# A fused four-layer kernel: TensorE's order of work over a pair, front in pieces among product steps or front and products each in one piece

### What does this kernel compute?

```python
x = x + x @ W0.T + 0.5 * (x @ lora_A[pick]) @ lora_B.T          # L0: low rank of 32, picked per block
x = x + einsum('bct,bcd->bdt', x, w1[condition])                # L1: 64x64 over the tokens, picked per block
x = x + x @ W2.T + 2 * einsum(h, gates, B)                      # L2: top 2 of 8 experts, rank 16, h = x @ A
x = x + x @ W3.T + bias + coeff[b] * (x @ (2 * mask[b] - 1))    # L3: mask int32, 1024x1024 per block
```

### What does the change do?

TensorE does the front of pair t in one piece, then y of pair t+1, then the 16 product steps of pair t itself, with the turn of x3's second half after the first four. The groups of products now alternate between the output's halves (`part_of`), so that the first two need only the first half of x3t. ScalarE, VectorE and the queue of SyncE get the matching order: yt of pair t+1 is copied after slice 10 of pair t; the next pair's x, g and labelers are loaded after the eighth mask slice is issued; both stores of a pair are issued together before the masks of a later pair. The last pair is treated by hand.

```diff
+        def part_of(s):
+            return s // 4 % 2, 4 * (s // KT) + s % 4
...
@@ sync
             def iteration(t, prefetch):
-                q = t - 1
-                if prefetch:
-                    sp.wait_ge(y_done, 2 * t + 2)
-                    load_g(t + 1)
-                    load_x(t + 1)
-                    sp.wait_ge(a_lo_ok, t + 1)
-                    load_a(labelers_of(t + 1))
                 for s in range(STEPS):
-                    sp.wait_ge(slice_used, STEPS * q + s + 1)
-                    load_mask(q + 1, s)
-                    if s == 9:
-                        sp.wait_ge(out_ok, 2 * q + 3)
-                        store(q, 0)
-                sp.wait_ge(out_ok, 2 * q + 4)
-                store(q, 1)
+                    if s == 8 and prefetch:
+                        sp.wait_ge(y_done, 2 * t + 4)
+                        load_g(t + 2)
+                        load_x(t + 2)
+                        sp.wait_ge(a_lo_ok, t + 2)
+                        load_a(labelers_of(t + 2))
+                    sp.wait_ge(slice_used, STEPS * t + s + 1)
+                    load_mask(t + 1, s)
+            iteration(0, True)
+            with sp.Fori(1, PAIRS - 2) as t:
+                store_pair(t - 1)
                 iteration(t, True)
...
@@ scalar
+            def iteration(t, more):
+                for s in range(3, 6):
+                    to_sign(t, s)
                 low_hi(t)
+                to_sign(t, 6)
                 exponent(t)
+                to_sign(t, 7)
+                to_sign(t, 8)
+                gt_upper(t)
+                if more:
+                    a_hi(t + 1)
+                to_sign(t, 9)
+                x3_copy(t, 0)
+                to_sign(t, 10)
+                x3_move(t, 0)
+                x3_copy(t, 1)
+                if more:
+                    y_hi(t + 1, 0, r2)
+                    y_hi(t + 1, 1, r1)
+                for s in range(11, 13):
                     to_sign(t, s)
+                x3_move(t, 1)
+                for s in range(13, STEPS):
                     to_sign(t, s)
+                for s in range(3) if more else ():
+                    to_sign(t + 1, s)
...
@@ vector
+            def iteration(t, back, more):
+                if back:
+                    finish(t - 1, 0)
+                merge(t, 2)
+                merge(t, 3)
                 pick_low(t)
+                merge(t, 4)
                 low_lower(t)
+                merge(t, 5)
                 route_top(t)
                 route_gates(t)
+                merge(t, 6)
                 gt_lower(t)
+                if back:
+                    finish(t - 1, 1)
+                if more:
                     make_g(t + 1)
                     a_lo(t + 1)
+                for s in range(7, 11):
                     merge(t, s)
+                if more:
+                    y_lo(t + 1, 0, r2)
+                    y_lo(t + 1, 1, r1)
+                for s in range(11, STEPS):
+                    merge(t, s)
+                for s in range(2) if more else ():
+                    merge(t + 1, s)
...
@@ tensor
-            front = [("back", 0)] + [("v", k) for k in range(KT)] + [("x3", 0, k) for k in range(3)] + [("low",)]
-            front += [("x3", 0, 3), ("x3", 0, 4), ("x3", 0, 5), ("lora",), ("x3", 0, 6), ("x3", 0, 7), ("x3", 1, 0)]
-            front += [("back", 1), ("x3", 1, 1), ("gated",), ("x3", 1, 2), ("x3", 1, 3), ("tail", 0), ("back", 2), ("turn",)]
-            front += [("x3", 1, 4), ("x3", 1, 5), ("x3", 1, 6), ("x3", 1, 7), ("tail", 1), ("back", 3)]
+            front = [("v", k) for k in range(KT)] + [("x3", 0, k) for k in range(3)] + [("low",)]
+            front += [("x3", 0, 3), ("x3", 0, 4), ("x3", 0, 5), ("lora",), ("x3", 0, 6), ("x3", 0, 7)]
+            front += [("x3", 1, 0), ("x3", 1, 1), ("x3", 1, 2), ("gated",), ("x3", 1, 3), ("x3", 1, 4), ("x3", 1, 5)]
+            front += [("tail", 0), ("x3", 1, 6), ("x3", 1, 7), ("turn",), ("tail", 1)]
...
             def iteration(t):
-                x3_turn(t - 1, 1)
-                y_parts(t)
                 for item in front:
                     front_work(t, item)
+                y_parts(t + 1)
+                back_group(t, 0)
+                x3_turn(t, 1)
+                for n in range(1, 4):
+                    back_group(t, n)
```

More of the change, by code:

```diff
@@ L251, in load_mask @@
             def load_mask(q, s):
-                sp.dma_start(slot(s), pair_of(mask_v[:, s // KT, s % KT], q).rearrange("a p b f -> p (a b) f"))\
+                h, k = part_of(s)
+                sp.dma_start(slot(s), pair_of(mask_v[:, h, k], q).rearrange("a p b f -> p (a b) f"))\
                     .then_inc(mask_ok[s], 16)
@@ L297, in _, with store_pair @@
                 load_mask(0, s)
+            def store_pair(q):
+                for h in range(2):
+                    sp.wait_ge(out_ok, 2 * q + h + 3)
+                    store(q, h)
             def iteration(t, prefetch):
-                q = t - 1
-                if prefetch:
-                    sp.wait_ge(y_done, 2 * t + 2)
-                    load_g(t + 1)
-                    load_x(t + 1)
-                    sp.wait_ge(a_lo_ok, t + 1)
-                    load_a(labelers_of(t + 1))
-                for s in range(STEPS):
-                    sp.wait_ge(slice_used, STEPS * q + s + 1)
-                    load_mask(q + 1, s)
-                    if s == 9:
-                        sp.wait_ge(out_ok, 2 * q + 3)
-                        store(q, 0)
-                sp.wait_ge(out_ok, 2 * q + 4)
-                store(q, 1)
-            with sp.Fori(1, PAIRS - 1) as t:
+                for s in range(STEPS):
+                    if s == 8 and prefetch:
[9 more added lines that the diff above has]
+                store_pair(t - 1)
                 iteration(t, True)
-            iteration(PAIRS - 1, False)
+            store_pair(PAIRS - 3)
+            iteration(PAIRS - 2, False)
+            store_pair(PAIRS - 2)
             q = PAIRS - 1
@@ L451, in x3_move @@
                 act.wait_ge(turned, 2 * t + h + 1)
-                if not (isinstance(t, int) and t == 0):
-                    act.wait_ge(slice_used, STEPS * (t - 1) + KT + KT // 2 * (h + 1))
                 hi(x3t[:, 4 * h:4 * h + 4, :, :], turn_ps[:, :].rearrange("p (k b n) -> p k b n", k=KT // 2, b=2))\
@@ L467, in gt_upper @@
                 hi(gt_hi[:, :], r2[:, 0:P]).then_inc(gt_hi_ok, 1)
[L469 to L475, removed]
+            def iteration(t, more):
+                for s in range(3, 6):
+                    to_sign(t, s)
                 low_hi(t)
-                to_sign(q, 14)
-                to_sign(q, 15)
+                to_sign(t, 6)
                 exponent(t)
-                for s in range(3):
-                    to_sign(t, s)
[L482 to L487, removed]
+                to_sign(t, 7)
[12 more added lines that the diff above has]
+                for s in range(11, 13):
+                    to_sign(t, s)
+                x3_move(t, 1)
+                for s in range(13, STEPS):
                     to_sign(t, s)
-                x3_move(t, 0)
-                to_sign(t, 7)
-                x3_copy(t, 1)
+                for s in range(3) if more else ():
+                    to_sign(t + 1, s)
             to_sign(0, 2)
[L494 to L505, removed]
+            iteration(0, True)
             with act.Fori(1, PAIRS - 1) as t:
@@ L508, in _ @@
             iteration(PAIRS - 1, False)
[L509 to L512, removed]
         @block.vector
@@ L606, in merge @@
                 dve.wait_ge(sign_ok, STEPS * q + s + 1)
-                h, k = s // KT, s % KT
+                h, k = part_of(s)
                 if isinstance(q, int) and q == 0:
@@ L677, in finish @@
             def finish(q, h):
-                dve.wait_ge(slice_used, STEPS * q + KT * (h + 1))
+                if isinstance(q, int) and q == PAIRS - 1:
+                    dve.wait_ge(slice_used, STEPS * q + KT)
+                else:
+                    dve.wait_ge(slice_used, STEPS * q + 12 + 4 * h)
                 dve.wait_ge(stored, 16 * (2 * q + h + 1))
@@ L682, in finish @@
                     .then_inc(out_ok, 1)
[L684 to L690, removed]
+            def iteration(t, back, more):
[3 more added lines that the diff above has]
+                merge(t, 3)
                 pick_low(t)
-                merge(q, 13)
+                merge(t, 4)
                 low_lower(t)
-                merge(q, 14)
+                merge(t, 5)
                 route_top(t)
                 route_gates(t)
-                merge(q, 15)
-                for s in range(2):
-                    merge(t, s)
+                merge(t, 6)
                 gt_lower(t)
-                finish(q, 0)
-                if prefetch:
+                if back:
+                    finish(t - 1, 1)
+                if more:
                     make_g(t + 1)
                     a_lo(t + 1)
```

(53 more changed lines are left out.)

### What did one profiled run look like?

How to read it: one execution, slowest core, us unless ns; L and a number is a source line. 1 busy time by engine, 2 the same in 40 slices (tenths; PEclk the granted TensorE clock), 3 DMA queues, 4 the chain that set the end, 5 groups by cost and what they waited for, 6 DMA issues and landing times.

```text
span 677.4 us, 13192 instructions
## 1 busy us (share of the span) xinstructions
PE 644.6 (95%) x4222; PEld 435.0 (64%) x4222; DVE 445.2 (66%) x699; ACT 472.0 (70%) x740; POOL 13.5 (2%) x25
## 2 busy tenths in 40 slices
PE   8999999889999999999999999999999999999996
PEld 8999999765555555565656464646464646565653
DVE  5622131759595959595959595959595959595956
ACT  5421123588787878787878787878786969696875
POOL 3100000100000000000000000000000000000000
PEclk9999999999999999999999999999999999999999
DMA  8410053977989898989798979897979898989692
GB/s 334 127 63 31 31 188 112 353 275 250 315 261 304 261 308 263 307 257 307 247 318 266 310 253 304 255 319 245 319 250 313 251 301 267 313 250 307 218 290 109
DMA packets 89518, 170.23 MB, mean 251 GB/s; under 512 B 9762, under 2 KB 14754, under 8 KB 89506
## 3 DMA queue, kind: packets, MB, share of 16 engines
q1 hardware_dynamic: 89218, 169.69, 77.1%
q10 hardware_dynamic: 288, 0.40, 0.2%
HBM read 161.67 MB, written 8.39 MB: 251 GB/s over the span
## 4 chain that ended last, share of the span: by engine, by line
PE 83%; issue 6%; ACT 5%; DVE 3%; DMA 1%; SPq 1%; ACTq 1%; DVEq 0%; POOL 0%; POOLq 0%
PE c L839 24%; PE d L877 24%; PE r L759 8%; PE r L816 7%; PE c L759 5%; ACT w_right L425 4%; PE c L853 3%; PE turn_ps L861 3%; PE r L803 3%; PE d L759 3%; DVE yt L519 2%; PE c L851 1%; DMA mask_left<-in_mask 1%; PE r L848 1%; PE c L877 1%
## 5 line engine op out<-in xcount | busy, mean ns | idle before, releaser
L611 DVE TENSOR_TENSOR w_right<-w_right,q_raw 128x1024 f32<-128x1024 f32 x128 | 152.5, 1221 | 65.5 <-ACT w_right L425 65.0
L425 ACT ACTIVATE w_left<-mask_left,minus_c,twice_c 128x512 f32<-128x512 int32 x256 | 187.7, 804 | 2.3 <-DMA mask_left<-in_mask 2.3
L425 ACT ACTIVATE w_right<-mask_right,minus_c,twice_c 128x512 f32<-128x512 int32 x256 | 183.8, 806 | 0.1
L839 PE MATMUL c<-pv_hi,yt 128*128 128x448 f32 (+1 forms) x512 | 170.6, 394 | 0.0
L611 DVE TENSOR_TENSOR w_left<-w_left,q_raw 128x1024 f32<-128x1024 f32 x128 | 152.7, 1222 | 19.0 <-ACT w_left L425 18.9
L877 PE MATMUL d<-w_left,x3t 128*64 128x512 f32 x512 | 116.7, 598 | 0.0
L877 PE MATMUL d<-w_right,x3t 128*64 128x512 f32 (+1 forms) x512 | 114.1, 586 | 2.5 <-DVE w_right L611 2.5
L839 PEld LDWEIGHTS c<-pv_hi,yt 128*128 128x128 f32 x512 | 97.0, 190 | 27.2 <-issue 12.2
L839 PE MATMUL c<-pv_lo,yt 128*128 128x512 f32 (+1 forms) x256 | 97.2, 380 | 0.0
L877 PEld LDWEIGHTS d<-w_right,x3t 128*64 128x64 f32 x512 | 33.7, 136 | 66.8 <-issue 53.8
L877 PEld LDWEIGHTS d<-w_left,x3t 128*64 128x64 f32 x512 | 34.0, 136 | 61.2 <-issue 59.9
(11 more groups left out here) (110 smaller groups left out, 672.0 us busy)
## 6 DMA issues: line engine op xcount, KB each, us to landing
mask_left<-in_mask SPq DMA_DIRECT2D x128, 512.0 KB, 6.5
mask_right<-in_mask SPq DMA_DIRECT2D x128, 512.0 KB, 6.5
x_in<-in_x SPq DMA_DIRECT2D x16, 512.0 KB, 4.7
out_x<-out_sb SPq DMA_DIRECT2D x31, 256.0 KB, 6.5
a_raw<-in_labelers SPq DMA_DIRECT2D x32, 128.0 KB, 2.7
q_raw<-in_w3t SPq DMA_DIRECT2D x8, 512.0 KB, 5.5
m_raw<-in_m2ext SPq DMA_DIRECT2D x7, 580.0 KB, 9.8
m_raw<-in_w SPq DMA_DIRECT2D x6, 512.0 KB, 3.3
```

Source lines behind the costliest of these rows:

```text
L425: ins = nc.scalar.activation(slot(s, False)[:, b, :], slot(s)[:, b, :], ACT.Identity, scale=twice_c[:, bass.ds(2 * q + b, 1)], bias=minus_ ...
L611: nc.vector.tensor_tensor(slot(s, False), slot(s, False), wide, ALU.add).then_inc(w_ok, 1)
L839: ins = mm(c_ps[h][:, 0:n_cols], yt[:, k, a, :], b[:, k, cols], start=(k == 0 and n == 0), stop=False)
```

### What were the times without the change?

| | |
|---|---|
| median of 3 runs | 679.83 us (679.43 to 680.33) |
| profiled execution, its own time | 679.24 us |
| its span | 677.4 us |
| PE busy | 644.6 us, 95% of the span |
| ACT busy | 472.0 us, 70% |
| DVE busy | 445.2 us, 66% |
| granted TensorE clock | 0.997 |
| DMA engines, mean busy share of one pair (439.41 to 473.74 us) | 0.87, 284 GB/s |
| a group of four product steps on PE (16 matmuls) | 3.65 us |
| one merge on DVE (128x1024) | 1.22 us |

### Did it help?

Change in run time: -3.9%.

The changed kernel takes 654.09 us (653.07 to 654.60, 4 runs) beside 680.08 us for the kernel before on the same chip: ratio 0.961 (95% interval 0.958 to 0.964). That is faster, and by more than forecast: the range ended at 657 us.

The account below looks back on a forecast made before the run. The prediction took TensorE to bound the kernel through the sixteen pairs. Its terms, 679.8 - 21.9 - 2.5 + 3 + 5 + 1.5, gave 664.9 us; it predicted 665 us, range 657 to 674 us.

Parts of the forecast that it names:

- The wait on yt goes: minus 21.9 us.: Before the v passes, TensorE's 1.46 us wait for VectorE's low part of yt goes: minus 21.9 us over 15 pairs.
- The merges at the end: minus 2.5 us.: At the end, the products' wait for merges that ScalarE feeds late goes: minus 2.5 us.
- 32.9 us of TensorE's work a pair.: In each pair, TensorE's work is 32.9 us, against an estimated loop of 33.2 us through the mask queue.
- The router chain on VectorE: 3 us.: Between lora pass and turn of gated, VectorE's 2.7 us chain just fits 3.5 us; allowed 0.2 us a pair, 3 us.
- The store behind the masks delays finish, g and y: 5 us.: In the queue, the first half's store lands behind masks at 330 GB/s; finish, g, y wait: 0.3 us a pair, 5 us.
- The first pair: 1.5 us.: In the first pair, the low chain stands behind slices just loaded and may lose 1.5 us more than before.
- the two allowances for waits: Added per pair: 3 us for the router chain on VectorE and 5 us for the store behind the masks.

### Why was the prediction wrong in size, and what made the kernel faster?

The direction was right; the time came out 11 us under the 665 us forecast and 3 us under the range.

**Main cause.** TensorE lost two kinds of time. About 16.4 us of the 26.2 us by which the span fell (677.4 to 651.2 us) are waits that went, foremost the one of 1.46 us a pair, 21.9 us in all, in which the v passes stood for the copies of yt (less 5.5 us of smaller waits that are new or gone elsewhere). It went because y is now made ahead of 14.6 us of product work instead of 3.65 us. With y put behind the products, and front and products otherwise in one piece each, a wait of 2.1 us a pair on yt came back and the kernel took 703.1 us against 654.1 us; 31.5 of these 49 us are that wait, and the rest are waits and a lower clock that came with it. The other 9.8 us are busy time: entering and leaving a run of products costs about 0.3 us, and there are two runs a pair instead of four. Seven single passes a pair put among the products cost 30.4 us more than the same seven in a row behind them (701.2 against 670.8 us); six of the seven cut a run, which makes 0.34 us a cut. Compared without waits, a pair of the old order (y and the low-rank copy moved ahead in it) takes 32.77 us and a pair of the new order 32.16 us, and 0.61 us x 15 pairs = 9.2 us.

- **"The wait on yt goes: minus 21.9 us."** Right. But moving y is not enough in the old order: with y alone moved one product group ahead the kernel took 673.6 us, since 12.5 us of waits came back at the low-rank copy, behind five merges at ScalarE's pace. With that copy moved ahead of one merge as well it took 665.8 us, with up to 5.4 us of waits now at gt_lo. In the one-piece front only two merges, of slices made ready during the products, stand before that copy; there the chains had no wait in any pair but the first.
- **"The merges at the end: minus 2.5 us."** Right but for 0.9 us that stayed.
- **"32.9 us of TensorE's work a pair."** This is the step that failed. The prediction took the busy time as unchanged and had no term for it. It is 32.21 us now instead of 32.87 us, and 9.8 us less over the span. The rows to see it were in the trace before: a pass of 448 columns next to a product group took 0.30 us from start to start, and 0.20 us between passes of its own kind. Where a single front pass was put among the products, its weight load begins at the moment of the matmul itself (616.33 us for both), with nothing loaded ahead. The Trainium skill, "TensorEngine Tiling (Array Packing)", Key Properties, says that changing the tiling mode drains TensorE, while changing only the tile does not. The trace agrees as far as it goes: the products use 64 columns of the array each, the front passes 128, and every change cost 0.1 to 0.2 us. A change of number format, in which the two kinds differ too, is not it by itself: the turn of gated, f32 among fp32r passes of the same 128x128 shape, had its weights loaded 0.20 us ahead and cost 0.11 us, as in a row of turns. That it is the shape is likely and not shown: no run changed the shape alone.
- **"The router chain on VectorE: 3 us."** Not there. From the lora pass to the turn of gated TensorE needs 3.35 us, and gated was ready 0.4 us before. The chain fitted, as its 2.7 us against 3.5 us had said beforehand; the 0.2 us a pair was an allowance with no row behind it.
- **"The store behind the masks delays finish, g and y: 5 us."** Mechanism right, size 3.5 us, in six pairs. With g made ahead of the finish the kernel took 649.3 us, and TensorE was busy for all of a stretch of 420 us. The second finish stood 3.7 us for the store in a pair of the changed kernel; that costs something only through what is queued behind it. The queue also moved more than the 330 GB/s that the sum used: 388 GB/s in a stretch of the kernel with y behind the products.
- **"The first pair: 1.5 us."** Too small: the low chain there stands behind merges whose masks have only just been asked for. The single waits of the first pair are 3.7 and 3.0 us instead of 2.1, 0.8 and 0.5 us, 3.3 us more.

With the measured terms the sum closes: 677.4 - 21.9 - 1.6 - 9.8 + 3.5 + 3.3 = 650.9 us, for a span of 651.2 us. (The 9.8 us are the measured difference itself, so this checks the waits: 16.7 us by the list for 16.4 us of idle time.) The term for busy time, absent, and the two allowances for waits, 8 us for 3.5 us, are the miss.

One part is only partly settled: the old order with y alone moved is busy for 2.6 us more than before (647.2 against 644.6 us). At the wait on the low-rank copy the passes on its two sides no longer overlap, which counts 0.21 us a pair more as busy; the wait on yt, which went, had counted 0.07 us a pair. Over 14 pairs that gives 2.0 of the 2.6 us, and the rest is open.

### What carries over to other kernels?

Count the changes between kinds of matmul (the shape of the weights in the array) in an interleaved order, and price one by the starts of the instructions on either side: equal matmuls do not mean equal busy time. A long run of work that needs nothing new is the place to hide a copy chain, but what stands in the other engines' queues ahead of the next small chain decides whether the wait goes or only moves. An operation that TensorE needs soon should not stand behind one that waits for a store.

### What did the runs show of the hardware?

- A front pass (weights 128x128) between products (128x64) costs 0.20 us beyond its own pace, and the run of products around it 0.14 us. In all 90 such cuts cost 30.4 us, with the idle time of TensorE equal within 0.5 us. A change of number format alone, f32 among fp32r at 128x128, showed no cost.
- With y behind the products TensorE had, in each pair, a gap of 2.1 us between 1.2 us of small matmuls and the v passes. After the gap at 412.96 us the granted clock was 0.67 over 415.20 to 418.60 us, a mix of its two levels, 2.4 and 1.2 GHz, and back at 1.00 by 422 us. In the next pair, with the same gap, it stayed at 1.00. The low stretch cost 1.31 us of busy time. The Trainium skill, "TensorE: Matmul & The Clock Gate", section "Wait — 56ns, not 53.3ns?", names the same two levels. The kernel before, with gaps of 1.46 us, kept 1.00 through the thirteen pairs shown.
